# The softmax maximum negated on DVE and given to ACT's exponential as bias, 64 columns at a time from PSUM

### What is the reference?

```python
q = (xn @ q_w + q_b).reshape(Bx, Tx, H, -1)
k = (xn @ k_w + k_b).reshape(Bx, Tx, H, -1)
att = jnp.einsum('bnhl,bmhl->bnmh', q, k)
att = att + (1.0 - mask) * -1000000.0
att = jax.nn.softmax(att, axis=2)
y = jnp.einsum('bnmh,bmhl->bnhl', att, v).reshape(Bx, Tx, Dx)
...
h = h * dA + (dt_t * u_t)[:, :, None] * B_t[:, None, :]    # scan over 64 tokens
y = jnp.einsum('bdn,bn->bd', h, C_t)
```

### What was edited?

DVE's maximum is written with its sign turned, and DVE's subtraction into `prob` is gone. ACT reads the scores from PSUM in eight instructions of 64 columns, each with its own bias column, where it took one exponential of 512 columns from SBUF. The bank of the scores is given back by ACT's last exponential instead of DVE's subtraction. The fourth pair's maximum and exponential are one unit earlier (19 and 21 for 20 and 22).

```diff
-SHIFT_AT = (1, 14, 17, 20, 34, 36, 44, 46)
+SHIFT_AT = (1, 14, 17, 19, 34, 36, 44, 46)
-EXP_AT = (3, 16, 19, 22, 36, 39, 46, 48)
+EXP_AT = (3, 16, 19, 21, 36, 39, 46, 48)
...
             def exp_pair(j, products, pr):
-                products.taken(act, f"S{pr}")
-                nc.scalar.activation(prob[:, pr % 2], prob[:, pr % 2], ACT.Exp).then_inc(p_ready, 1)
+                act.wait_ge(max_ready, j * PAIRS + (pr + 1))
+                if pr >= 2:
+                    products.ready(act, f"T{pr - 2}")
+                for a in range(2 * SUB):
+                    cols = slice(a * T, a * T + T)
+                    ins = nc.scalar.activation(prob[:, pr % 2, cols], products.bank(f"S{pr}")[:, cols], ACT.Exp, bias=smax[:, pr % 2, a:a + 1])
+                ins.then_inc(products.taken_sem(f"S{pr}"), 1)
...
-            def shift_scores(j, products, pr):
+            def largest_scores(j, products, pr):
                 products.ready(vec, f"S{pr}")
                 sc = products.bank(f"S{pr}").rearrange("p (a m) -> p a m", m=T)
-                link(v.tensor_reduce(smax[:, pr % 2], sc, AX_X, ALU.max))
                 if pr >= 2:
-                    products.ready(vec, f"T{pr - 2}")
-                v.tensor_tensor(prob[:, pr % 2].rearrange("p (a m) -> p a m", m=T), sc,
-                                smax[:, pr % 2].unsqueeze(2).broadcast_to([P, 2 * SUB, T]), ALU.subtract).then_inc(products.taken_sem(f"S{pr}"), 1)
+                    products.taken(vec, f"S{pr - 2}")
+                v.tensor_reduce(smax[:, pr % 2], sc, AX_X, ALU.max, negate=True).then_inc(max_ready, 1)
...
             def turn_probs(j, products, pr):
-                pe.wait_ge(p_ready, j * PAIRS + (pr + 1))
+                products.taken(pe, f"S{pr}")
```

More of the change, by code:

```diff
@@ L214, in build @@
         emptied = [sem("emptied0"), sem("emptied1"), sem("emptied2")]
-        p_ready = sem("p_ready")
+        max_ready = sem("max_ready")
         y_ready, o_ready = sem("y_ready"), sem("o_ready")
@@ L881, in attention_step @@
                 if k in SHIFT_AT:
-                    shift_scores(a, products, SHIFT_AT.index(k))
+                    largest_scores(a, products, SHIFT_AT.index(k))
                 for part in range(4):
@@ L1172 @@
 VEC_DONE = VEC_GATE + 8 + IC + 8 + 4
-VEC_AHEAD, VEC_ATTENTION, VEC_MIDDLE = 1, PAIRS + 4, 2 + IC * (TAPS - 2)
+VEC_AHEAD, VEC_ATTENTION, VEC_MIDDLE = 1, 4, 2 + IC * (TAPS - 2)
 def vec_steps_before(i):
```

### Where does the old version spend its time?

The page is one execution under the profiler, slowest core; times in us unless marked ns, Lnnn a source line. Parts: engine busy times, 40 slices in busy tenths (PEclk is TensorE's granted clock), DMA queues, the critical chain, the costliest instruction groups (busy, mean ns, idle before and its releaser), DMA issues.

```text
span 2901.8 us, 38253 instructions
## 1 busy us (share of the span) xinstructions
PE 2040.7 (70%) x10696; PEld 948.0 (33%) x10696; DVE 2541.8 (88%) x3453; ACT 1629.8 (56%) x2900; POOL 2021.8 (70%) x1380
## 2 busy tenths in 40 slices
PE   2877677786877767687786768778676877856554
PEld 2543234242433423233342323334232333422111
DVE  2246898999999999999999999999999999999997
ACT  1356565665656656565665656466565646656542
POOL 0005596876858687685868768586776858788897
PEclk8778788887877888787788878778887878878765
DMA  4013333332343233234323323432332343233340
GB/s 134 8 32 89 70 95 71 90 82 57 80 95 95 66 94 79 60 80 95 95 66 94 77 61 80 95 95 66 94 73 66 80 95 87 67 87 87 87 101 16
DMA packets 166905, 227.86 MB, mean 79 GB/s; under 512 B 31089, under 2 KB 83217, under 8 KB 166738
## 3 DMA queue, kind: packets, MB, share of 16 engines
q1 hardware_dynamic: 166738, 226.27, 32.5%
HBM read 175.24 MB, written 50.99 MB: 78 GB/s over the span
## 4 chain that ended last, share of the span: by engine, by line
POOL 37%; issue 32%; DVE 14%; PE 7%; ACT 6%; SPq 1%; DMA 1%; POOLq 1%; DVEq 0%; ACTq 0%
POOL bu L431 30%; DVE hp L849 6%; POOL hp L440 4%; DVE hp L858 3%; POOL xt L420 2%; PE front L976 2%; ACT da L606 1%; POOL gate L453 1%; DVE stats L758 1%; PE front L1008 1%; PE front L1004 1%; DVE pre L822 1%; ACT z L497 1%; ACT stage L509 1%; PE acc L1085 1%
## 5 line engine op out<-in xcount | busy, mean ns | idle before, releaser
L431 POOL TENSOR_TENSOR bu<-rep,b_rep 128x512 f32<-128x512 f32 x1024 | 1570.4, 1543 | 643.3 <-DVE hp L849 611.6
L849 DVE TENSOR_TENSOR_SCAN hp<-da,bu 128x512 f32<-128x512 f32 x1024 | 1234.4, 1211 | 146.8 <-ACT da L606 125.9
L606 ACT ACTIVATE da<-rep,a_col 128x504 f32<-128x504 f32 x1024 | 698.4, 685 | 490.9 <-DVE hp L849 470.9
L858 DVE TENSOR_TENSOR hp<-hp,c_rep 128x512 f32<-128x512 f32 x832 | 648.6, 781 | 0.0
L1085 PE MATMUL acc<-hp,sel_red 128*32 128x512 f32 x2048 | 366.9, 797 | 367.2 <-DVE hp L858 367.1
L976 PE MATMUL front<-xm,w_in 128*128 128x512 f32 x512 | 311.0, 741 | 42.1 <-ACT stage L509 26.6
L440 POOL TENSOR_TENSOR hp<-hp,c_rep 128x512 f32<-128x512 f32 x192 | 255.1, 1329 | 0.0
L446 POOL TENSOR_TENSOR stage<-stage,u 128x512 f32<-128x512 f32 x64 | 102.6, 1603 | 183.2 <-DVE stage L842 183.2
L1085 PEld LDWEIGHTS acc<-hp,sel_red 128*32 128x32 f32 x2048 | 45.5, 122 | 559.0 <-DVE hp L858 302.0
L970 PE MATMUL front<-ident,z 128*128 128x128 f32 x256 | 64.0, 416 | 167.0 <-ACT z L497 85.5
L976 PEld LDWEIGHTS front<-xm,w_in 128*128 128x128 f32 x512 | 108.2, 234 | 213.3 <-issue 118.7
(11 more groups left out here) (111 smaller groups left out, 2964.6 us busy)
## 6 DMA issues: line engine op xcount, KB each, us to landing
rep<-staged SPq DMA_DIRECT2D x512, 256.0 KB, 6.2
staged<-stage SPq DMA_DIRECT2D x64, 512.0 KB, 3.8
xt<-in_x SPq DMA_DIRECT2D x16, 512.0 KB, 6.1
gate<-gate_rows SPq DMA_DIRECT2D x32, 256.0 KB, 4.0
xz<-in_x SPq DMA_DIRECT2D x16, 512.0 KB
x_rows<-xt SPq DMA_DIRECT2D x16, 512.0 KB, 4.8
x_keep<-x_rows SPq DMA_DIRECT2D x16, 512.0 KB, 4.3
out_x<-gate SPq DMA_DIRECT2D x16, 512.0 KB, 3.2
```

Source lines behind the costliest of these rows:

```text
L431: nc.gpsimd.tensor_tensor(bu[:, k % BU_RING], rep4[:, c % 2, 1, q], b_rep[:, g], ALU.mult).then_inc(bu_ready, 1)
L606: nc.scalar.activation(seqs(da[k % 2][:])[:, :, 1:T], seqs(rep4[:, c % 2, 0, q])[:, :, 1:T], ACT.Exp, scale=a_col[:, u:u + 1]).then_inc(da ...
L849: v.tensor_tensor_scan(hp[:, k % HP_RING], da[k % 2][:], bu[:, k % BU_RING], 0.0, ALU.mult, ALU.add).then_inc(scanned, 1)
L858: v.tensor_tensor(slot, slot, c_rep[:, k // QD % NG], ALU.mult).then_inc(ch_ready, 1)
```

### What were the times without the change?

| what | value |
|---|---|
| median of 3 runs | 2904.72 us (2902.89 to 2908.75) |
| the profiled execution: time, span | 2903.64 us, 2901.8 us |
| DVE busy | 2541.8 us (88%), 3453 instructions |
| PE busy | 2040.7 us (70%) |
| POOL busy | 2021.8 us (70%) |
| ACT busy | 1629.8 us (56%), 2900 instructions |

### What was expected?

DVE was taken to bound the kernel, its scans nearly without gaps. Gains and losses summed to 1.2 us a tile, 17 us in 14 tiles, less about 5 us in two tiles without a scan: 2892 us, range 2850 to 2928.

### Did it help?

Change in run time: +0.53%.

The changed kernel takes 2917.07 us (median of 9 runs, 2915.03 to 2922.25), against 2902.89 us for the kernel before in the same comparison: a ratio of 1.0053, 95% interval 1.0038 to 1.0068. It is slower by half a per cent. The span of its profiled execution is 2916.3 us, 14.5 us more than before.

The account below looks back on a forecast made before the run.

Parts of the forecast that it names:

- DVE saves 0.82 us for each pair, all in its own order: On DVE, the removed subtraction and the idle ahead of it: 105 us for 128 pairs, at most 92 us counting.
- Eight exponentials take about 1.7 us, 1.1 to 1.2 us more than one: On ACT, eight exponentials of 64 columns replace one of 0.63 us: some 145 us more in all.
- Pair 5, the sixth of a tile's eight, loses 1.7 us: Exponential behind softplus, ahead of a decay DVE waits for; next step-size product needs the bank ACT returns: 1.7 us lost.
- The product behind the bank: At pair 5, the next step-size product, which now needs the bank ACT gives back; counted within the 1.7 us loss.
- Pair 0 loses 0.3 us: At a tile's first pair, where ACT is already late: a loss of 0.3 us.
- Pairs 1, 4, 6 and 7 gain 3.2 us, pairs 2 and 3 nothing: Where ACT waits, four pairs keep nearly all of 0.82 us; at two, the later bank delays V1 and transpose: zero.
- The two tiles without a scan lose about 5 us: In the two tiles whose attention has no scan beside it: a loss of about 5 us, subtracted from the tiles' gain.
- the way to the other side: Exponentials take 2.4 us, held banks stall PE ahead of X and step sizes: tile loses 2 us, about 2935 us.

Follow-up runs that it names:

- the first and the sixth pair short: The changed kernel with one exponential of 512 columns at pairs 0 and 5, eight of 64 at the other six: 2887.09 us, ratio 0.9967 to the kernel before.

### Why was the prediction wrong?

I forecast 2892 us, 11 us faster; the kernel took 2917 us, 14 us slower (ratio 1.0053). The main cause of the outcome: cutting the exponential into eight instructions costs nearly as much as DVE saves. With one exponential for a pair (two heads' scores) from PSUM in place of eight, which leaves out the own maximum of seven of the eight blocks, the changed kernel took 2851 us, 66 us less. The later return of the scores' bank, 16 us, tips the sum. Three steps add up to the change: the kernel before with only the bank's return moved to ACT and the fourth pair one unit earlier took 2920 us (before 2904 in that comparison: 16 us by the medians, some 25 by the ratio); taking DVE's subtraction away from that, with one exponential that now reads PSUM with a bias, brought it to 2851 us, 69 us less; eight exponentials in place of one brought it to 2917 us, 66 us more by the medians, some 60 by the ratios to the kernel before. Eight exponentials alone, in the kernel before, cost 63 us, some 72 by the ratio.

The steps below go by the 64 units of a tile (one scan each) and by its eight pairs, numbered from 0; stretches of units are means over tiles 1 to 12.

- *DVE saves 0.82 us for each pair, all in its own order.* Right in size where DVE had nothing else to wait for: the stretch of a tile with the fifth pair fell from 36.15 to 35.36 us, that with the last two pairs from 11.92 to 10.47 us. The 69 us for the subtraction are two thirds of its 105 us.
- *Eight exponentials take about 1.7 us, 1.1 to 1.2 us more than one.* Right: ACT's next instruction started 1.58 us behind the first of the eight, and 0.52 us behind the single one before (1381.55 and 1382.07). The Trainium skill, page ScalarE: Activation LUTs, section What ACT_TABLE_LOAD costs, puts an activation with a bias column at about 280 ns and 0.833 ns for each column, an estimate of 333 ns for 64 columns and 707 for 512; the traces agree, with 326 and 679 ns. From 679 and 326 ns, as an estimate, a column costs 0.79 ns (353 over 448) and 64 of them 50 ns. The eight started 0.20 us apart (1.58 over 8), so about 0.15 us of each is not its columns.
- *Pair 5, the sixth of a tile's eight, loses 1.7 us.* This is the step that failed: units 36 to 44 of the tile's 64 went from 18.29 to 22.66 us, 4.4 us more. The prediction named both the longer exponential and the later bank and gave one sum for them, 1.7 us, without a term for either; measured, they are two delays, one after the other, and the sum was too small by 2.7 us. The decay behind the exponential comes first, and then ACT waits for the product that the bank held up. In all four kernels in which ACT gives that pair's bank back, units 40 to 44 took 9.98 or 9.99 us, and in all three in which DVE does, 7.58 us, whatever the exponential's length: 2.4 us for the bank. Of these, 1.68 us are the next scan's delay (2.32 to 4.00 us from unit 40 to 41) and 0.73 us one product on DVE that POOL's work now meets (1.82 to 2.55 us from unit 42 to 43; told in the last section). The exponential's length is another 1.9 us in units 36 to 40 (12.67 with eight; 10.80 with one, in tiles of 10.1 us and of 11.4 to 11.6 us).
- *The product behind the bank* had no price of its own in the 1.7 us. It took 2.07 us against 1.02 us before. It was made behind the exponential, and ahead of it PE now stood idle for 6.13 us; the granted clock over the product was 0.50, the lower of the two levels, where it had been 1.00 before. About 1.05 us of the 2.07 us go with the clock. The two windows, of the changed kernel and of the kernel before (busy us of each engine, then PEclk):

```profile
1214.20:1216.40 2.20, 2.12 (x4) 0.63 (x6) 1.48 (x2) 0.61 (x3) 0.18 (x1) 0.50 0.00 0
```

```profile
1376.90:1378.00 1.10, 1.10 (x8) 0.34 (x6) 1.10 (x2) 0.77 (x2) 1.10 (x2) 1.00 0.00 0
```

- *Pair 0 loses 0.3 us.* It lost 0.97 us as a mean of two kinds of tile. In six of tiles 1 to 12 units 0 to 4 took 11.3 us, 0.4 us more than the 10.94 us before, close to the forecast: the scan of unit 4 waited 1.1 us longer for the decay (2.14 us for 1.02), and DVE's saving paid most of it. In the other six they took 12.2 to 13.4 us: there DVE's maximum also waited for PE's scores, 0.76 to 1.99 us, which it did in none of the twelve before. The granted clock of the stretch was 0.50 in these six, 0.84 to 0.86 in the short ones, and 0.66 to 0.97 before.
- *Pairs 1, 4, 6 and 7 gain 3.2 us, pairs 2 and 3 nothing.* The first nearly came about. Units 14 to 26, with pairs 1, 2 and 3, fell by 2.22 us where pair 1 alone is worth 0.8: pair 2 kept its saving too (2.58 to 1.76 us from unit 17 to 18), pair 3 added nothing, and 0.6 us fell from unit 24 to 25, which isn't the subtraction's, since the kernel with only the bank's return and the fourth pair moved had it as well (2.50 to 1.86 us).
- *The two tiles without a scan lose about 5 us* (the first two, whose attention stands ahead of every scan). They lost nothing: the first scan came at 245.8 us in both kernels. With one exponential for each pair it came at 227.5 us.
- Of the way to the other side that I named, exponentials of 2.4 us and stalls by the bank ahead of X and of the step sizes, at 2935 us, the stall ahead of the step sizes came, at pair 5. The eight exponentials took 1.73 us, and ahead of X, the second layer's input, the wait shrank: PE's wait for the scores' bank there was 53.4 us before and is 28.9 us now. A stall that I hadn't named came at pair 0: PE waited 66.2 us in all, 14 times and up to 6.7 us, for the exponential ahead of the next product in that pair's bank, against 8.9 us for DVE before; units 4 to 14 took 23.15 us in both kernels, so no loss is seen there.

With the one failed term set right, from 1.7 to 4.4 us, the forecast of 1.2 us gained in each tile becomes 1.5 us lost; the smaller misses, a loss at pair 0 and gains in the stretch of pairs 1 to 3, take it to the measured 0.9 us.

What stays open: putting the sixth pair back to the old way took 2886 us, 31 us less than the change where its stretch promised 61. Of twelve tiles six ran units 36 to 40 in about 13.3 us at a granted clock of 0.76, five in 10.1 us at 1.00. With the first and the sixth pair short, 1.2 of 3.4 us in each tile came back elsewhere. What sets PE's clock in each tile wasn't tried apart from the rest, so how much of the 66 us for the eight exponentials comes by way of it is open, and of the 18 us ahead of the first scan it isn't known which pairs hold them.

### What carries over to other kernels?

Work moved from a full engine to one that is idle on average is paid for where the second engine stands ahead of something that the first one waits for; look at each of those places in the timeline, and add delays that follow one another instead of taking the larger. An instruction cut into eight can cost far more than its columns: here eight of 64 columns kept ACT for 1.58 us where one of 512 had kept it for 0.52 us, so that one subtraction of 0.69 us was exchanged for about 1.1 us of ACT. And when an operation is removed, see what it released: here it gave a shared bank back early, and the bank's next user had been made in idle time until then.

### What did the hardware show that was not expected?

The same PE work, in the same kernel, took 10.14 us in one tile and 13.29 us in another from unit 36 to unit 40, at a granted clock of 1.00 and 0.76, with equal counts on DVE and ACT. In this pipeline PE isn't the fullest engine, and yet the tile with the lower clock was 3.15 us longer in this stretch. The clock wasn't changed by itself in any run, so that it is the cause is read from the timelines and not shown.

DVE's product with `c_rep` had no instruction changed, yet its mean rose from 781 to 811 ns, 25 us in all. One of them, at 1221.77 in the changed kernel, took 1.50 us where others take 0.67 us. POOL's timeline then, and the product at the same place of a tile before, with POOL's instruction there:

```profile
1221.44 1.27 POOL L446 TENSOR_TENSOR stage<-stage,u 128x512 f32<-128x512 f32 x1
```

```profile
1388.03 0.77 DVE L858 TENSOR_TENSOR hp<-hp,c_rep 128x512 f32<-128x512 f32 x1
```

```profile
1388.21 1.71 POOL L446 TENSOR_TENSOR stage<-stage,u 128x512 f32<-128x512 f32 x1
```

Before, DVE started first and POOL's instruction was the longer one; now POOL starts first, at 1221.44, it ends at 1222.71, and DVE's product ends 0.56 us after it. This product took 1.49 or 1.50 us in each of the first 14 tiles in the four kernels in which ACT gives the sixth pair's bank back, and at most 0.77 us in the three in which DVE does: the later bank moves DVE behind POOL here, and that is 0.73 us of its 2.4 us in each tile. The Trainium skill, page SBUF — State Buffer, section SBUF: two separate sides, has DVE, in an operation with two inputs in SBUF, and GpSimd take a shared pair of ports as a lock for a whole instruction. The rows agree with that: whichever started first kept its short time, 0.77 us on DVE before and 1.27 us on POOL now. No run here took POOL's part away.
